# Early queries, a new order of roundings, and one transposition of the maxima with four transfers in an attention and gate kernel

### Which function is being tuned?

```python
q = (x @ wq).reshape(Bq, Tq, N_KV, N_REP, HEAD_DIM)
k = jnp.einsum('bkhl,ld->bkhd', (x @ wk_down).reshape(Bq, Tq, N_KV, D_LAT), wk_up)
v = jnp.einsum('bkhl,ld->bkhd', (x @ wv_down).reshape(Bq, Tq, N_KV, D_LAT), wv_up)
scores = jnp.einsum('bqhrd,bkhd->bhrqk', q, k) * scale
scores = jnp.where(causal, scores, jnp.finfo(scores.dtype).min)
probs = jax.nn.softmax(scores, axis=-1)
y = jnp.einsum('bhrqk,bkhd->bqhrd', probs, v).reshape(Bq, Tq, N_HEADS * HEAD_DIM) @ wo
...
xn = _layernorm(x)
s = _L0_attn_ref(xn, ...)
g = _silu(_L0_ffn_ref(xn, ...))
x = x + s * g
```

### What was edited?

The queries of sequences 0 and 1 and the keys of 0 to 2 are made inside the first stage, those of 2 and 3 in `join`. ScalarE runs one exponential of a single element ahead of the second stage. In a step, ScalarE takes the maxima first, then the exponentials of tiles 4 and 5, and rounds tile 4 before the queries and tile 3 after them; GpSimd takes the remainders of tiles 4 and 5 ahead of the residual sum. The maxima are transposed at once, 16 columns to 16 rows of 128, and written by four transfers of four rows each, where two transposes and two transfers stood.

```diff
-        m_row = sb("m_row", [H, T], f16)
+        m_row = sb("m_row", [TB * H, 128], f16)
...
-        LAGS1, FIRST1 = 6, 10
+        LAGS1, FIRST1 = 6, 14
...
+        Q_EARLY, K_EARLY = {9: (0,), 11: (1,)}, {10: (0, 1), 12: (2,)}
+        OPENED = 4
...
-        ROUNDED = (1, 2, 0, 3, 4, 5)
+        ROUNDED = (1, 2, 0, 4, 3, 5)
...
-                        sp.dma_start(q_stack[KR:KM, :, b % CYC, g, :],
-                                     m_row[R * g:R * g + R, :]).then_inc(m_stacked[b % 2][g], 16)
+                        for j in range(TB):
+                            rows = slice(H * j + R * g, H * j + R * g + R)
+                            sp.dma_start(q_stack[KR:KM, :, b % CYC, g, 128 * j:128 * j + 128], m_row[rows, :]).then_inc(m_stacked[b % 2][g], 16)
...
                     remainder(s - 5, 1)
                     remainder(s - 5, 2)
                     cut(s - 5, 5)
+                if live(s - 5, looped):
+                    remainder(s - 5, PU - 2)
+                    remainder(s - 5, PU - 1)
                 b = s - 7
...
                     nc.gpsimd.tensor_tensor(res[:, b % CYC, :, :], sg[:, b % 2, :, :], x_in[:, b % CYC, :, :], ALU.add).then_inc(res_ok, 1)
-                if live(s - 5, looped):
-                    remainder(s - 5, PU - 2)
-                    remainder(s - 5, PU - 1)
...
+            def query_lead(b, o, w):
...
+                act.wait_ge(q_ps, b + o + 1)
+                nc.scalar.copy(q_hi[:, b % CYC, :, :], bank[0][:, :].rearrange("p (g t) -> p g t", g=G)).then_inc(q_hi_ok, 1)
...
+            def key_lead(b, o, w, looped):
...
+                act.wait_ge(k_ps, b + o + 1)
+                nc.scalar.copy(k_parts[:, 0, c, :], k_columns(b, looped)[0:G * L, :]).then_inc(k_hi_ok, 1)
...
-                if live(s - 5, looped):
-                    exponent(s - 5, PU - 2)
                 b = s - 4
...
-                            act.wait_ge(done, 16 * (uses(b - 1, w, 2) + 1))
-                    nc.scalar.mul(m_row[:, :], bank[0][0:H, 0:T], 1.0 / M_UNIT).then_inc(m_row_ok, 1)
+                            act.wait_ge(done, TB * 16 * (uses(b - 1, w, 2) + 1))
+                    nc.scalar.mul(m_row[:, :], bank[0][0:TB * H, 0:128], 1.0 / M_UNIT).then_inc(m_row_ok, 1)
                 if live(s - 5, looped):
+                    exponent(s - 5, 4)
+                    exponent(s - 5, 5)
                     leading(s - 5, 0)
-                    exponent(s - 5, 5)
+                    leading(s - 5, 4)
+                b = s
+                if live(b, looped) and b >= OPENED:
+                    query_lead(b, o, w)
+                if live(s - 5, looped):
                     leading(s - 5, 3)
...
-                if live(s - 5, looped):
-                    leading(s - 5, 4)
                     leading(s - 5, 5)
...
-            join(step1, step2)
+            join(step1, opened)
+            act.wait_ge(dve_const, 1)
+            nc.scalar.activation(warm[:, :], ones_row[:, 0:1], ACT.Exp).then_inc(warm_ok, 1)
...
+            def opened(k):
+                pe.wait_ge(xT_lo_ok, B - 1)
+                pe.wait_ge(q_lo_ok, 2 + k)
+                queries(2 + k, 0)
+                if k == 1:
+                    pe.wait_ge(xT_lo_ok, B)
+                    pe.wait_ge(k_lo_ok, 3)
+                    keys(3, 0, False)
...
             def step1(s, o, w, looped):
+                if not looped:
+                    for b in Q_EARLY.get(s, ()):
+                        pe.wait_ge(xT_lo_ok, s - 2)
+                        pe.wait_ge(parts_step, 2)
+                        queries(b, 0)
+                    for b in K_EARLY.get(s, ()):
+                        pe.wait_ge(xT_lo_ok, s - 2)
+                        keys(b, 0, False)
                 b = s - 2
                 if live(b, looped):
                     pe.wait_ge(xn_ok, b + o + 1)
+                    if not looped and s - 1 in Q_EARLY:
+                        pe.wait_ge(q_lo_ok, Q_EARLY[s - 1][-1] + 1)
+                    if not looped and s - 1 in K_EARLY:
+                        pe.wait_ge(k_lo_ok, K_EARLY[s - 1][-1] + 1)
...
-                    for j in range(TB):
-                        last = tr(bank[0][0:H, 128 * j:128 * j + 128], neg_max[:, b % 2, j, :], ident[:, :])
-                    last.then_inc(mT_ps, 1)
+                    tr(bank[0][0:TB * H, 0:128], neg_max[:, b % 2, :, :].rearrange("p j h -> p (j h)"), ident[:, :]).then_inc(mT_ps, 1)
```

More of the change, by code:

```diff
@@ L134, in layernorm_mla_attention_times_routed_ffn_gate @@
         sel_idx = sb("sel_idx", [B, 8], u32)
+        warm = sb("warm", [1, 1])
         x_in = sb("x_in", [128, CYC, TB, D])
@@ L169, in layernorm_mla_attention_times_routed_ffn_gate @@
         last_step = sem("last_step")
-        small_T, small_cp = sem("small_T"), sem("small_cp")
+        small_T, small_cp, warm_ok = sem("small_T"), sem("small_cp"), sem("warm_ok")
         last_T, last_cp = sem("last_T"), sem("last_cp")
@@ L224, in run, with join @@
                 step(s, 0, 0, False)
-        def join(step1, step2):
+        def join(step1, opened):
             for k in range(LEFT):
                 step1(B + LAGS1 - LEFT + k, 0, 0, False)
-                if k < BEGUN:
-                    step2(k, 0, 0, False)
+                if k < 2:
+                    opened(k)
         LEFT, BEGUN = 5, 3
-        LAGS1, FIRST1 = 6, 10
+        LAGS1, FIRST1 = 6, 14
         LAGS2, FIRST2 = 9, 10
         KQ_READ = {4: 8, 6: 12}
+        Q_EARLY, K_EARLY = {9: (0,), 11: (1,)}, {10: (0, 1), 12: (2,)}
+        OPENED = 4
         def uses(b, w, n):
@@ L270, in k_buf, with k_columns @@
             return (b + 1) % CYC
-        def k_bank(b, looped):
-            return bank[0] if looped or b > BEGUN else bank[6]
+        def k_columns(b, looped):
+            if not looped and b < OPENED:
+                return bank[6][:, T * (b % 2):T * (b % 2) + T]
+            return bank[0][:, 0:T]
         def live(b, looped):
@@ L459, in _ @@
             run(pool, step1, LAGS1, FIRST1, begun=FIRST1, left=LEFT)
+            def opened(k):
+                pass
             def step2(s, o, w, looped):
@@ L520, in _ @@
                               bank[2 + i][:, :].rearrange("p (e n) -> p e n", e=2), 0.3).then_inc(tab_cp, 1)
+            def query_lead(b, o, w):
+                if b >= CYC:
+                    for done in q_stacked[b % CYC // 2]:
+                        act.wait_ge(done, Q_STACK_DMAS * uses(b, w, CYC))
+                    act.wait_ge(q_lo_ok, b + o - CYC + 1)
+                act.wait_ge(q_ps, b + o + 1)
+                nc.scalar.copy(q_hi[:, b % CYC, :, :], bank[0][:, :].rearrange("p (g t) -> p g t", g=G)).then_inc(q_hi_ok, 1)
+            def key_lead(b, o, w, looped):
+                c = k_buf(b)
+                if b + 1 >= CYC:
+                    act.wait_ge(k_stacked[c // 2], K_STACK_DMAS * uses(b + 1, w, CYC))
+                act.wait_ge(k_ps, b + o + 1)
+                nc.scalar.copy(k_parts[:, 0, c, :], k_columns(b, looped)[0:G * L, :]).then_inc(k_hi_ok, 1)
             def step1(s, o, w, looped):
@@ L532, in step1 @@
                     nc.scalar.copy(stored(b, o, 0), bank[(0, 6)[b % 2]][:, 0:T]).then_inc(xT_hi_ok, 1)
+                if not looped:
+                    for b in Q_EARLY.get(s, ()):
+                        query_lead(b, 0, 0)
+                    for b in K_EARLY.get(s, ()):
+                        key_lead(b, 0, 0, False)
                 b = s - 3
@@ L560, in _, with opened @@
             run(act, step1, LAGS1, FIRST1, begun=3, left=LEFT)
+            def opened(k):
+                query_lead(2 + k, 0, 0)
+                if k == 1:
+                    key_lead(3, 0, 0, False)
             def step2(s, o, w, looped):
@@ L586, in step2 @@
                         for done in m_stacked[(b - 1) % 2]:
-                            act.wait_ge(done, 16 * (uses(b - 1, w, 2) + 1))
-                    nc.scalar.mul(m_row[:, :], bank[0][0:H, 0:T], 1.0 / M_UNIT).then_inc(m_row_ok, 1)
+                            act.wait_ge(done, TB * 16 * (uses(b - 1, w, 2) + 1))
+                    nc.scalar.mul(m_row[:, :], bank[0][0:TB * H, 0:128], 1.0 / M_UNIT).then_inc(m_row_ok, 1)
                 if live(s - 5, looped):
+                    exponent(s - 5, 4)
+                    exponent(s - 5, 5)
                     leading(s - 5, 0)
-                    exponent(s - 5, 5)
-                    leading(s - 5, 3)
[L593 to L600, removed]
-                if live(s - 5, looped):
-                    leading(s - 5, 4)
+                    leading(s - 5, 4)
[3 more added lines that the diff above has]
+                if live(s - 5, looped):
+                    leading(s - 5, 3)
                     leading(s - 5, 5)
@@ L610, in step2 @@
                 b = s
[L611 to L616, removed]
+                if live(b, looped) and b >= OPENED:
+                    key_lead(b, o, w, looped)
                 if live(s - 4, looped):
```

(74 more changed lines are left out.)

### What did one profiled run look like?

One profiled execution on the slowest core, in us unless ns is written; L12 is line 12 of the kernel. 1 busy time (PEld: TensorE's weight loads), 2 busy tenths in 40 slices (PEclk: granted clock), 3 DMA queues, 4 the chain that ended last, 5 costly groups with the idle time before them and its releaser, 6 DMA issues.

```text
span 419.9 us, 15123 instructions
## 1 busy us (share of the span) xinstructions
PE 382.7 (91%) x4772; PEld 320.4 (76%) x4772; DVE 336.6 (80%) x860; ACT 321.5 (77%) x718; POOL 272.9 (65%) x364
## 2 busy tenths in 40 slices
PE   0989999999878999999999999999999999999764
PEld 0868999999745678887888877888878888876553
DVE  3558999998576888888788887888878888788761
ACT  1345778877618899898988989989899898988760
POOL 4215777676103878778877788877887778887521
PEclk9988999999979999999999999999999999999985
DMA  8433555565133333234242343323434234342110
GB/s 249 126 121 131 169 189 184 175 195 183 38 90 77 98 82 92 84 89 112 76 121 82 85 111 95 99 82 85 110 87 108 82 84 115 83 116 76 46 33 25
DMA packets 50953, 45.02 MB, mean 107 GB/s; under 512 B 5939, under 2 KB 40548, under 8 KB 50916
## 3 DMA queue, kind: packets, MB, share of 16 engines
q1 hardware_dynamic: 47650, 42.39, 36.0%
q10 hardware_dynamic: 3266, 2.16, 1.8%
HBM read 11.80 MB, written 4.19 MB: 38 GB/s over the span
## 4 chain that ended last, share of the span: by engine, by line
PE 61%; POOL 17%; issue 6%; ACT 5%; DVE 4%; DMA 2%; SPq 2%; POOLq 1%; ACTq 0%; DVEq 0%
POOL big L478 16%; PE bank L1096 8%; PE bank L945 7%; PE bank L923 6%; PE bank L1079 5%; PE bank L1098 5%; PE bank L1147 4%; PE bank L1123 4%; PE bank L1149 3%; PE bank L1148 3%; PE bank L933 3%; ACT big L569 2%; PE bank L1124 2%; PE bank L913 2%; PE bank L1127 2%
## 5 line engine op out<-in xcount | busy, mean ns | idle before, releaser
L478 POOL TENSOR_TENSOR big<-big 128x512 f16<-128x512 f32 x120 | 150.4, 1266 | 4.2 <-ACT big L578 1.6
L830 DVE TENSOR_REDUCE neg_max<-bank 128x2 f32<-128x512 f32 (+1 forms) x192 | 130.6, 684 | 24.5 <-PE bank L1098 23.2
L569 ACT ACTIVATE big<-bank 128x512 f32<-128x512 f32 x192 | 112.2, 594 | 24.7 <-PE bank L1124 24.2
L578 ACT CAST big<-big 128x512 f16<-128x512 f32 x192 | 114.1, 614 | 0.0
L1147 PE MATMUL bank<-v_w,big 128*128 128x33 f16 x768 | 68.4, 178 | 11.0 <-POOL big L478 6.0
L1147 PEld LDWEIGHTS bank<-v_w,big 128*128 128x128 f16 x768 | 61.2, 96 | 22.2 <-POOL big L478 8.7
L1096 PE MATMUL bank<-k_stack,q_stack 96*128 96x128 f16 (+1 forms) x512 | 73.8, 249 | 4.2 <-DMA q_stack<-q_lo 2.4
L467 POOL TENSOR_SCALAR_AFFINE_SELECT big<-big 128x512 f32<-128x512 f32 x64 | 40.7, 637 | 47.5 <-ACT big L569 47.5
L1149 PE MATMUL bank<-v_w,big 128*128 128x33 f16 x768 | 67.9, 177 | 0.0
L1148 PE MATMUL bank<-v_w,big 128*128 128x32 f16 x768 | 67.9, 177 | 0.0
L1148 PEld LDWEIGHTS bank<-v_w,big 128*128 128x128 f16 x768 | 60.2, 96 | 0.9
(11 more groups left out here) (167 smaller groups left out, 785.6 us busy)
## 6 DMA issues: line engine op xcount, KB each, us to landing
big<-big SPq DMA_DIRECT2D x32, 321.0 KB, 2.7
q_stack<-q_hi SPq DMA_DIRECT2D x64, 128.0 KB, 2.5
x_in<-L_attn_x SPq DMA_DIRECT2D x32, 128.0 KB, 2.3
q_stack<-q_lo SPq DMA_DIRECT2D x64, 64.0 KB, 2.2
x_in<-L_attn_x SPq DMA_DIRECT2D x16, 256.0 KB, 3.1
out<-zth SPq DMA_DIRECT2D x16, 256.0 KB, 3.1
v_w<-v_all SPq DMA_DIRECT2D x16, 132.0 KB, 2.1
k_stack<-k_parts SPq DMA_DIRECT2D x30, 64.0 KB, 2.1
```

The lines of the kernel that those rows point to most:

```text
L478: nc.gpsimd.tensor_tensor(p_lo[:, b % 2, t, :], probs[:, t, :], p_hi[:, b % 2, t, :], ALU.subtract).then_inc(lo_rest, 1)
L569: nc.scalar.activation(probs[:, t, :], bank[4 + t % 2][:, :], ACT.Exp).then_inc(exp_ok, 1)
L578: nc.scalar.copy(p_hi[:, b % 2, t, :], probs[:, t, :]).then_inc(p_hi_ok, 1)
L830: nc.vector.tensor_reduce(neg_max[:, b % 2, blk, R * g + heads.start:R * g + heads.stop], bank[2 + u % 2][:, :].rearrange("p (h k) -> p h ...
```

### How long did it take before?

| | |
|---|---|
| time, median of 3 | 422.92 us (422.07 to 423.17) |
| profiled execution: its time / its span | 421.77 us / 419.9 us |
| busy TensorE, VectorE, ScalarE, GpSimd | 91%, 80%, 77%, 65% of the span |
| busy in 200 to 300 us: the same four | 97%, 84%, 89%, 79% |
| granted clock of TensorE, 108 to 120, 120 to 133, 133 to 388 us | 1.00, 0.74, 1.00 |
| one steady step (from one issue of the maxima at 246.47 to the next at 255.22) | 8.75 us |

### What was expected?

The prediction took the passage into the attention steps and TensorE's order, busy 97% of a steady step, to decide. Passage -5, exponential -1 and steady steps about zero gave 423 - 6 = 417 us, between 409 and 425.

### Did it help?

The kernel now needs 2.0% more time.

The changed kernel takes 431.98 us (median of 4, 428.31 to 435.15) against 422.5 us before: ratio 1.0196, 95% interval 1.0109 to 1.0282. Compared a second time it took 430.51 against 424.79 us: 1.0165, 1.0069 to 1.026. It is slower, by 1 to 3%. Some executions, 435.15 us here, fall in a slower state of the chip; they count in the medians, and the ratios leave them out.

A forecast was written before the change was run, and what follows sets the result against it.

The forecast's parts named there:

- about zero: Steady steps: up to -0.35 us a step against a 0.8 us stand; 15 odd steps -5, 14 even +5 or 6.
- the new order: Steady steps: tile 4 rounded earlier, its remainder ahead of the residual sum, removing a wait up to 0.3 us in 27 steps.
- One transposition: Steady steps: one transposition of the maxima in place of two saves half of 0.22 us.
- TensorE stands about 0.8 us in each even step: Even steady steps: second group's maxima go out about 1.3 us later, less 0.4 sooner ready, so TensorE stands about 0.8 us.
- The passage from the first stage to the steps: First stage to attention steps: first scores near 113, about 7 us earlier, less some 2 us for moved roundings; -5 us.
- the exponential run ahead: Passage to the second stage: one exponential run ahead of it, about -1 us.
- The 2 us by which the first stage was to grow: First stage: VectorE and ScalarE are busy there, so the moved roundings lengthen it by some 2 us.
- The other side: Steady steps: odd ones gain nothing, every even one loses 1.3 us, +18 - 6 gives 435 us; slower had chance 0.16.

### Why was the prediction wrong?

The main cause of the loss is the number of transfers on SyncE. All transfers of these stages are issued by one engine one after the other, and each issue into `q_stack` takes it about 0.64 us, at 1 KB as at 128 KB. An even step of the changed kernel issues twelve, 7.7 of about 8.8 us. With two transposes and two transfers put back, and all else of the change kept, the kernel took 412.98 us; with the same two transposes and four transfers 430.73; the kernel before with the one transpose and four transfers alone took 437.42, against 423 to 425 for the kernel before in the same comparisons. No run issued the maxima from a second engine, which would tell SyncE's time from what the transfers do once they are issued. From 133 us on TensorE's granted clock is 1.00 before and after, so it has no part in the steps. The Trainium skill, "DMA: Bandwidth & Descriptors", section "Issuing engines are not separate DMA queues", calls the sequencer's time for an issue usually small relative to the DMA itself. Here it is 0.64 us beside a landing of 1.62 us, and what counts is the sum of twelve in a row.

The step of the prediction that failed is "about zero" over all steps: a gain of up to 0.35 us in every step from the new order, against a loss in every even one. In two traces of the changed kernel the 31 steps take 8.0 and 8.5 us more than before. With two transfers kept they take 8.0 us less than before, so the gain was smaller than the 10 us assumed (0.35 in 29 steps), and the two more transfers cost 16 us, not 11 (0.8 in 14 steps). By stretches, from one trace each:

| steps | gain of the new order, two transfers kept, us | cost of four transfers with one transpose, us |
|---|---|---|
| first 11 | 0.4 | 5.5 |
| next 15 | 6.0 | 6.1 |
| last 5 | 1.6 | 4.3 |

Point by point:

- One transposition saves 0.1 us a step: its size was right (0.11 us in the chain of waits instead of 0.22), but with four transfers the time is the same with one transposition or two (430.5 and 430.7 us).
- The new order takes away the wait for GpSimd, up to 0.35 us a step: right in the middle stretch, even a little low. With two transfers kept, most middle steps take 8.30 to 8.35 us instead of about 8.75. In the 16 other steps it gave 2.0 us together.
- TensorE stands about 0.8 us in each even step for the second group's maxima: right in mechanism and size in the middle of the kernel. There it stands 0.94 us, the transfer lands 1.62 us after its issue (1.7 was assumed, where the two times read from the kernel before allow 1.8), and steps of 8.35 and 9.16 us alternate.
- "About zero" was worked out on one pair of steps of the middle, where fifteen steps indeed took 131.56 us against 131.46, and then carried to all. The other sixteen lost 7.9 us. In the first eleven, instructions are still being loaded: the trace has packets of the instruction queues until about 216 us and again from about 360, and query transfers land up to 3.4 us after their issue, not 2.2. Of 11 late landings of queries and keys in the whole trace, 10 have such a packet begin while the transfer is under way. With four more steps written out ahead of the loop, the slow steps lasted four steps longer, and late landings went on to 252 us instead of 207. The kernel before has late landings too (up to 3.9 us), but TensorE waits only 0.2 us for transfers in that stretch. With two transfers kept and the new order it waits 3.3 us, its steps being shorter; with four it waits 7.7 us, the last query transfer going out 7.4 us after the first of the maxima's and not 6.1: the room is used up. That loading is what holds the transfers up is inferred from their lying together and moving together; how it does so was not tested.
- The last five steps lost 2.7 us without a wait for late queries or keys. TensorE waits there for the maxima as in the middle, and for VectorE's remainder of a tile, 2.2 us in all: in three of the steps the first of them takes 1.68 us instead of 0.68, GpSimd's subtraction having started 0.03 us before it. With two transposes and four transfers GpSimd starts 0.11 us or more behind VectorE, these remainders all take 0.68 us, and the five steps take 1.4 us less. The new order had brought the two starts close: in a middle step of the kernel before GpSimd starts 1.8 to 1.9 us after VectorE, in the changed one 0.16 to 0.29. That the near start is what lengthens the remainder was not tested by itself.
- The passage from the first stage to the steps, -5 us, and -1 for the exponential run ahead: mis-sized, about -2 for the passage. The prediction took 119.85 us for the first scores of the kernel before; these ran at 117.31, and 119.85 is the third of six groups. The first scores start 3.1 us sooner (114.17, with two transfers put back), but VectorE still has the first stage's last gates ahead of the first maxima, so the maxima start only 1.2 us sooner and their first copy 2. The prediction followed the chain through the transfers and did not ask what stood next behind it. The 2 us by which the first stage was to grow did not show: its last gate starts at 116.5 to 116.8 us instead of 116.6. The exponential run ahead took a load of ScalarE's function table, 1.28 us, out of the steps, from 128.53 to 116.76 us; its gain lies in the first step, 8.5 us instead of 9.2, and no run shows it by itself.
- The other side was named, 435 us, by a loss of 1.3 us in every even step with no gain in the odd ones. It got a chance of 0.16; the direction came true, not this mechanism, so that 435 lies near the measured 432 is luck.

The median holds one more part. In the profiled execution of the changed kernel the preparations ran slowly from about 15 to 30 us (eight matmuls 2.08 us instead of 1.16), which cost 6.6 us there, of which 5.0 were left at the first copy of the maxima (127.36 us against 122.39 in a second trace of the same kernel). In the second trace they did not, and its span was still 7.9 us longer than before: 2.1 won by the first maxima, 8.5 lost in the 31 steps, 1.5 behind the last of them. What made the preparations slow stayed open; the granted clock there was 1.00. The 1.5 us are not the transfers': with two put back the end is 1.9 us longer than before. Their cause stayed open too.

### What carries over to other kernels?

Count the issues on a transfer queue as work of an engine: twelve of 0.64 us fill a step of 8.8 us, however few bytes each moves. Moving one ahead of another only changes who waits. When a margin is read from one step, read it also where the kernel is not in its steady loop: here the middle broke even, and the steps at both ends lost 7.9 us. An order of two engines that rests on 0.2 us between their starts can turn over when something else comes later.

### What was not expected of the hardware?

- A transfer of 1 KB (the half maxima) holds SyncE for a median of 0.602 us, one of 2 KB 0.642, one of 128 KB (q_hi) about 0.60. The Trainium skill, "DMA: Bandwidth & Descriptors", section "Rules for kernel authors", advises to coalesce many small transfers. The runs agree: 412.98 us with two transfers of the maxima where four took 430.73.
- While instructions are being loaded, query transfers of one line land in 2.2 to 3.4 us; once the loop turns in place, in 2.2 each time. In the changed kernel 10 of 11 late landings have a packet of an instruction queue begin while they are under way.
- VectorE's remainder of a tile takes 0.68 us where GpSimd's own subtraction starts after it (273.49 and 273.77 us in the changed kernel), 1.21 us where that one is already under way (193.41 and 192.91 us), and 1.68 us where it starts just before (370.68 and 370.65 us). No run took the two apart.
